# Two-layer block with experts: the first experts' weighted rows are added to the residual by an accumulating scatter instead of being stored and gathered

## The edit

The expert rows no longer go through a table in DRAM. The router writes into each token's row, behind its 256 values, the two weights (as difference and second), the first choice's expert and the token's number. The experts' stage reads these numbers (`know`), multiplies the finished rows by their weight on ScalarE (`scale`) and adds them to the residual with an indirect DMA that accumulates (`send`, four scatters of 123 rows an item, each item's after the last item's have arrived); empty rows go to spare rows behind the residual. Each expert's last row of each sequence is stored too (`store_last`), and the joining stage adds it, weighted, for missed choices by one product on TensorE per 128 tokens (`lay`, `tell`, `tell_low`, `make_up`). In the joining stage the heads' weights stand in TensorE and the tokens stream (`project`), the result is transposed back (`turn_back`), and ScalarE copies it out (`keep_heads`, `keep`).

```diff
--- before.py
+++ after.py
@@ -111,6 +111,10 @@
 CHUNK = 64
 EPS = 1e-5
 ZERO_ROWS = 5
+W_DIFF, W_SECOND, FIRST_E, NUMBER, SENT = D, D + 1, D + 2, D + 3, D + 4
 PARTS = ((0, 0), (0, 1), (1, 0))
...
@@ -457,7 +461,10 @@
                     sp.dma_start(res0[it.g * R:(it.g + 1) * R, :].rearrange("(t p) d -> p t d", p=P), res[it.g % RES][:]).then_inc(stored[it.g % RES], 16)
                 unrolled(DEPTH, ITEMS, (9, store), (4, empty))
-                sp.wait_ge(emptied, 16 * ITEMS)
+                whole = GR // ZERO_ROWS
+                sp.dma_start(res0[T:T + whole * ZERO_ROWS, :].rearrange("(p r) d -> p (r d)", r=ZERO_ROWS), zeros[0:whole, 0:ZERO_ROWS * D]).then_inc(emptied, 16)
+                sp.dma_start(res0[T + whole * ZERO_ROWS:T + GR, :], zeros[0:GR - whole * ZERO_ROWS, 0:D]).then_inc(emptied, 16)
+                sp.wait_ge(emptied, 16 * (ITEMS + 2))
                 for i in range(RES):
                     sp.wait_ge(stored[i], 16 * len(range(i, ITEMS, RES)))
...
@@ -774,7 +781,11 @@
                     done(v.tensor_tensor(chosen[k][:], bc(which_f[:, :, k:k + 1], [P, NT, experts]),
                                          bc(number[:].unsqueeze(1), [P, NT, experts]), ALU.is_equal))
                     count[k] = n[0]
+                if sent is not None:
+                    done(v.tensor_copy(sent[:, :, FIRST_E], which_f[:, :, 0]))
+                    done(v.tensor_scalar(sent[:, :, NUMBER], own[:, 0, :], 1.0 - trash, None, ALU.add))
                 for k in range(choices):
+                    over = overs[k]
                     dve.wait_ge(counted, k + 1)
                     per_tile = tot[:].rearrange("p (t e) -> p e t", e=experts)
...
+                    if miss is None:
+                        done(v.tensor_copy(picks[k].read[:], row[:]))
                     done(v.tensor_tensor(tmp[:] if choices == 1 else total[:], own[:, k, :], row[:], ALU.subtract))
                     settle()
                     t_ = tmp if choices == 1 else total
@@ -823,7 +835,20 @@
                     done(v.reciprocal(picks[0].weight[:], total[:]))
                     settle()
                     done(v.tensor_tensor(picks[1].weight[:], picks[0].weight[:], tmp[:], ALU.mult))
+                    settle()
+                    done(v.tensor_tensor(sent[:, :, W_DIFF], picks[0].weight[:], picks[1].weight[:], ALU.subtract))
+                    done(v.tensor_copy(sent[:, :, W_SECOND], picks[1].weight[:]))
+                    for k in range(2):
+                        done(v.tensor_tensor(overs[k][:], overs[k][:], picks[k].weight[:], ALU.mult))
+                    settle()
+                    for k, to in enumerate((place, miss)):
+                        done(v.tensor_tensor(to[:], chosen[k][:], bc(overs[k][:].unsqueeze(2), [P, NT, experts]), ALU.mult))
+                    settle()
+                    done(v.tensor_tensor(miss[:], miss[:], place[:], ALU.add))
                 else:
+                    over = overs[0]
                     done(v.tensor_reduce(total[:], rel[:], axis=AX, op=ALU.add))
...
     with ExitStack() as ctx:
...
+        HELD = 5
+        mine, others = sb("mine", [P, SUB]), sb("others", [P, SUB])
+        weight_of = sb("weight_of", [P, HELD, SUB]); number = sb("number", [P, SUB]); to_row = sb("to_row", [P, HELD, SUB], U32)
+        expert_no = sb("expert_no", [P, E0]); spare = sb("spare", [P, SUB])
         xt = [two("xt_hi", [P, KD, GR], F32R), two("xt_lo", [P, KD, GR], F32R)]
         gate = two("gate", [P, GR]); prod = two("prod", [P, GR]); act_f = two("act", [P, GR])
         ht = [sb("ht_hi", [P, HC, GR], F32R), sb("ht_lo", [P, HC, GR], F32R)]
-        out = two("out", [P, SUB, D])
+        out = two("out", [P, SUB, D]); scaled_out = two("scaled", [P, SUB, D])
         pA = [ps(f"pA{i}", [P, GR]) for i in range(2)]
         pH = [ps(f"pH{i}", [P, GR]) for i in range(2)]; pG = [ps(f"pG{i}", [P, GR]) for i in range(2)]
...
-                    sp.wait_ge(out_stored[it.s], it.q * 16 + 16)
-                    sp.sem_inc(freed.sem, 1)
-                def store(it):
-                    row = at_row(sp, it, GR)
-                    sp.wait_ge(added.sem, added.at(it.g))
-                    Carrier.carry(sp)
-                    sp.dma_start(out_buf[bass.ds(row, GR), :].rearrange("(p t) d -> p t d", t=SUB), out[it.s][0:GP]).then_inc(out_stored[it.s], 16)
+                def store_last(it):
+                    e, u, j = expert(sp, it)
+                    if j:
+                        place = j * CAP0 - 1 - j * GR
+                        row = e + (j - 1) * E0
+                        sp.wait_ge(added.sem, added.at(it.g))
+                        Carrier.carry(sp)
+                        sp.dma_start(last[bass.ds(row if isinstance(row, int) else sp.snap(row), 1), :],
+                                     out[it.s][place // SUB:place // SUB + 1, place % SUB, :]).then_inc(last_stored, 16)
+                def free_out(it):
+                    e, u, j = expert(sp, it)
+                    if j:
+                        sp.wait_ge(last_stored, it.turn * 128 + (u * 64 + j * 16))
+                    sp.sem_inc(out_free.sem, 1)
+                def arrive(it):
+                    sp.wait_ge(sent[it.s], it.q * (16 * SUB) + 16 * SUB)
+                    sp.sem_inc(arrived.sem, 1)
                 def next_weights(it):
                     e, u, j = expert(sp, it)
...
-                freed.open(sp)
-                pipelined(sp, 5, ITEMS, UN, (0, load_x), (2, store), (3, free), (1, next_weights))
+                for stage in (out_free, arrived):
+                    stage.open(sp)
+                pipelined(sp, 5, ITEMS, UN, (0, load_x), (2, store_last), (2, free_out), (1, next_weights), (3, arrive))
                 for s in range(2):
-                    sp.wait_ge(out_stored[s], 16 * E0 * PER // 2)
+                    sp.wait_ge(sent[s], 16 * SUB * ITEMS // 2)
+                sp.wait_ge(last_stored, 16 * BATCH * E0)
             @block.vector
...
+                def know(it):
+                    e, u, j = expert(dve, it)
+                    held = it.lane % HELD
+                    dve.wait_ge(x_loaded[it.s], it.q * 16 + 16)
+                    dve.wait_ge(known.sem, known.at(it.g - 1))
+                    col = lambda c: x_in[it.s][0:GP, :, c]
+                    v.scalar_tensor_tensor(out=mine[0:GP], in0=col(FIRST_E), scalar=expert_no[0:GP, bass.ds(e, 1)], in1=col(W_DIFF),
+                                           op0=ALU.is_equal, op1=ALU.mult).then_inc(known.sem, 1)
+                    v.scalar_tensor_tensor(out=others[0:GP], in0=col(NUMBER), scalar=0.0, in1=spare[0:GP], op0=ALU.is_equal, op1=ALU.mult).then_inc(known.sem, 1)
+                    dve.wait_ge(known.sem, known.at(it.g, 2))
+                    dve.wait_ge(arrived.sem, arrived.at(it.g - HELD))
+                    v.tensor_tensor(weight_of[0:GP, held, :], mine[0:GP], col(W_SECOND), ALU.add).then_inc(known.sem, 1)
+                    v.scalar_tensor_tensor(out=number[0:GP], in0=col(NUMBER), scalar=-1.0, in1=others[0:GP], op0=ALU.add, op1=ALU.add).then_inc(known.sem, 1)
+                    dve.wait_ge(known.sem, known.at(it.g, 4))
+                    v.tensor_copy(to_row[0:GP, held, :], number[0:GP]).then_inc(known.sem, 1)
                 def hidden(it):
                     e, u, j = expert(dve, it)
...
                         if half == 0:
-                            dve.wait_ge(freed.sem, freed.at(it.g - 2))
+                            dve.wait_ge(out_free.sem, out_free.at(it.g - 2))
+                            dve.wait_ge(scaled.sem, scaled.at(it.g - 2))
...
@@ -1111,11 +1177,23 @@
                     if 1 <= j <= 3 and (not isinstance(e, int) or e + 1 < E0):
                         split_low(1 - u, j - 1, it.turn * 6 + (u * 3 + 3 + j))
+                def send(it):
+                    pool.wait_ge(scaled.sem, scaled.at(it.g))
+                    Carrier.carry(pool)
+                    pool.wait_ge(arrived.sem, arrived.at(it.g - 1))
+                    Carrier.carry(pool)
+                    for t in range(SUB):
+                        pool.indirect_dma_start(res0[:, :], bass.IndirectOffsetOnAxis(ap=to_row[0:GP, it.lane % HELD, t:t + 1], axis=0),
+                                                scaled_out[it.s][0:GP, t, :], None, compute_op=ALU.add).then_inc(sent[it.s], 16)
+                p.iota(expert_no[:], [[1, E0]], base=0, channel_multiplier=0, allow_small_or_imprecise_dtypes=True).then_inc(numbers, 1)
+                p.iota(spare[:], [[1, SUB]], base=T + 1, channel_multiplier=SUB, allow_small_or_imprecise_dtypes=True).then_inc(numbers, 1)
                 pool.wait_ge(first_split, 3)
                 pool.sem_inc(w_low, 3)
                 for stage in (h_low,):
                     stage.open(pool)
-                pipelined(pool, 5, ITEMS, UN, (1, hidden), (1, next_weights))
+                pipelined(pool, 5, ITEMS, UN, (3, send), (1, hidden), (1, next_weights))
```

(152 more changed lines are left out.)

49 lines of the change are left out of this document (27 added, 22 removed).

## The program it belongs to

```python
def _get_expert_inputs(x, logits, expert_capacity):
    top_k_logits, expert_indices = jax.lax.top_k(logits, K)
    expert_probs = jax.nn.softmax(top_k_logits, axis=-1)
    one_hot = jax.nn.one_hot(ei, E, dtype=jnp.int32)
    pos = jnp.cumsum(one_hot, axis=0) * one_hot - 1
    ...
    expert_inputs = buf.at[ei.ravel(), pos.ravel()].add(xr)
    return (expert_probs, pos, ei, expert_inputs)
...
cap = int(LOAD_FACTOR * K * Tt // E)
h = jnp.einsum('eti,eih->eth', einp2, w_c_fc) + b_c_fc
g = jnp.einsum('eti,eih->eth', einp2, w_gate) + b_gate
o = jnp.einsum('eth,eho->eto', jax.nn.silu(h * g), w_c_proj) + b_c_proj
...
def collect(eo, i, p, pr):
    sel = eo[i, p]
    return jnp.sum(pr[..., None] * sel, axis=1)
```

## Where the time went without the edit

| | |
|---|---|
| time, median of 3 runs | 4019.13 us (4006.82 to 4019.66) |
| the profiled execution's own time | 4015.93 us |
| its span | 4013.8 us |
| granted TensorE clock, mean | 0.944 |
| busy PE, DVE, ACT, POOL | 90%, 60%, 44%, 49% |

### One profiled run, no edit

How to read it: one execution, slowest core, us unless ns; L and a number is a source line. 1 busy time by engine, 2 the same in 40 slices (tenths; PEclk the granted TensorE clock), 3 DMA queues, 4 the chain that set the end, 5 groups by cost and what they waited for, 6 DMA issues and landing times. The chain is left out here.

```text
span 4013.8 us, 66738 instructions
## 1 busy us (share of the span) xinstructions
PE 3613.7 (90%) x20878; PEld 3002.5 (75%) x20880; DVE 2399.1 (60%) x4707; ACT 1765.8 (44%) x3085; POOL 1962.4 (49%) x1599
## 2 busy tenths in 40 slices
PE   8699969999999999999463999999979889999998
PEld 8466658888888888888352777777769757777776
DVE  6388833333333333333687777777755567777776
ACT  1478723333333333333013566656633465555553
POOL 2488714333343333422672454555558745455453
PEclk9799979999999999999555999999999989999999
DMA  9133321111111111100682111111137612111211
GB/s 302 44 96 109 98 82 54 50 43 60 39 56 46 47 52 41 62 31 21 212 267 79 50 55 56 56 55 54 45 109 213 191 42 56 56 52 54 59 50 36
DMA packets 201058, 319.30 MB, mean 80 GB/s; under 512 B 21808, under 2 KB 143408, under 8 KB 200704
## 3 DMA queue, kind: packets, MB, share of 16 engines
q1 hardware_dynamic: 180800, 262.95, 20.8%
q0 software_dynamic: 18432, 50.36, 4.1%
q10 hardware_dynamic: 1600, 3.15, 0.2%
HBM read 179.59 MB, written 136.77 MB: 79 GB/s over the span
## 5 line engine op out<-in xcount | busy, mean ns | idle before, releaser
L1107 POOL TENSOR_TENSOR m_ht_lo<-m_act,m_ht_hi 128x492 fp32r<-128x492 f32 x320 | 400.5, 1252 | 859.0 <-DVE m_ht_hi L1057 859.0
L1143 ACT ACTIVATE m_gate<-m_pG,m_gate_bias 128x492 f32<-128x492 f32 x320 | 215.4, 673 | 905.6 <-PE m_pG L1192 886.1
L1063 DVE SCALAR_TENSOR_TENSOR m_prod<-m_pH,m_cols,m_gate 128x492 f32<-128x492 f32 x320 | 233.6, 730 | 575.5 <-ACT m_gate L1143 450.1
L1209 PE MATMUL m_pO<-m_w_hi,m_ht_hi 128*123 128x256 f32 x1280 | 362.0, 283 | 1.7 <-issue 1.5
L1209 PE MATMUL m_pO<-m_w_hi,m_ht_lo 128*123 128x256 f32 x1280 | 359.3, 281 | 0.0
L1209 PE MATMUL m_pO<-m_w_lo,m_ht_hi 128*123 128x256 f32 x1280 | 358.7, 280 | 0.0
L1814 POOL TENSOR_TENSOR mb_seg_hi<-mb_da_hi,mb_upto 128x1024 fp32r<-128x1024 f32 x64 | 121.0, 1890 | 362.9 <-DVE mb_yz L1940 354.3
L1814 POOL TENSOR_TENSOR mf_seg_hi<-mf_da_hi,mf_upto 128x1024 fp32r<-128x1024 f32 x64 | 121.0, 1890 | 347.4 <-DVE mf_yz L1940 338.9
L1192 PE MATMUL m_pH<-m_xt_hi,m_w_hi 128*128 128x492 f32 x640 | 246.2, 385 | 10.7 <-issue 10.7
L1192 PE MATMUL m_pH<-m_xt_lo,m_w_hi 128*128 128x492 f32 x640 | 247.7, 387 | 0.0
L1192 PE MATMUL m_pG<-m_xt_lo,m_w_hi 128*128 128x492 f32 x640 | 247.3, 386 | 0.0
(11 more groups left out here) (456 smaller groups left out, 10825.9 us busy)
## 6 DMA issues: line engine op xcount, KB each, us to landing
m_raw<-in_w_experts SPq DMA_DIRECT2D x32, 768.0 KB, 5.2
dram_buf<-zeros SPq DMA_DIRECT2D x41, 480.0 KB, 7.7
m_x_in<-dram_buf SPq DMA_DIRECT2D x40, 492.0 KB
dram_out<-m_out SPq DMA_DIRECT2D x40, 492.0 KB
dram_xt<-c_xt SPq DMA_DIRECT2D x32, 512.0 KB, 4.8
mf_xt<-dram_xt SPq DMA_DIRECT2D x64, 256.0 KB, 2.7
mb_xt<-dram_xt SPq DMA_DIRECT2D x64, 256.0 KB, 2.7
dram_buf<-zeros SPq DMA_DIRECT2D x32, 320.0 KB, 3.7
```

Source lines behind the costliest of these rows:

```text
L1063: v.scalar_tensor_tensor(out=prod[hc % 2][:], in0=pH[hc % 2][:], scalar=cols[:, 0, bass.ds(e, 1), hc:hc + 1].rearrange("p o c -> p (o c)") ...
L1107: p.tensor_tensor(ht[1][:, hc, :], act_f[hc % 2][:], ht[0][:, hc, :].bitcast(F32), ALU.subtract).then_inc(h_low.sem, 1)
L1143: a.activation(gate[hc % 2][:], pG[hc % 2][:], ACT.Identity, bias=gate_bias[u][:, hc:hc + 1]).then_inc(gated.sem, 1)
L1209: last = t_.matmul(pO[half][0:GP, t, :], ht[a][:, hc, sub * GP:(sub + 1) * GP], pj(b, u, hc), start=(t == 0 and hc == 0 and n == 0), stop= ...
```

## Timing with the edit

Run time went down by 0.85%.

| | before | changed |
|---|---|---|
| median | 4019.13 us (5 runs) | 3981.46 us (5 runs) |
| profiled span | 4013.8 us | 3983.9 us |
| granted TensorE clock, mean | 0.944 | 0.948 |

The ratio of changed to before is 0.9915, with a 95% interval of 0.9899 to 0.9931. One of the changed kernel's five runs took 4894.99 us at a granted clock of 0.684 and is not in the ratio, which compares fast runs only; the other four lie between 3978.14 and 3985.62 us.

What follows compares the result with a forecast made beforehand. The prediction took GpSimd to pace the joining stage, with TensorE fully busy in the experts' stage. A 42 us gain less 11 us of costs gave 31 us, so 4019 became about 3987 us, range 3963 to 4014 us.

Steps and rivals of the forecast that it cites:

- GpSimd paces the joining stage: Joining stage before the change: four gather issues and one power on GpSimd make 6.1 us per item of 256 tokens.
- VectorE is a close second, at about 5.5 us an item: Joining stage before the change: VectorE's work takes about 5.5 us an item, and it waits for GpSimd's power.
- With its shorter work VectorE needs 4.8 us an item with gaps: Joining stage after the change: VectorE's work falls to 4.3 us an item, 4.8 us with semaphore gaps.
- The gain forecast for the stage: Joining stage: 32 items falling from 6.1 to 4.8 us each gain 42 us.
- TensorE's new products keep it beside VectorE: Joining stage: 4.1 us of narrow products become 2 us, plus 1.5 us of small products and transposes; TensorE not over VectorE.
- The last item's scatters cost about 5 us more than its store: End of the experts' stage: scaling, scattering and awaiting the last item costs about 5 us more than its store.
- Router 3 us: Router: some added 512 wide operations cost 3 us.
- slower start of the joining stage 3 us: Start of the joining stage: filling the rows of missed choices delays it by 3 us.
- The scatters could hold back the experts' TensorE by 2 us an item: Experts' stage: scatters delay GpSimd's low parts, TensorE waits, 80 us lost, about 4068 us; chance of slower 0.11.

## Afterwards

### Why the forecast time was right and its terms were not

The main cause of the 38 us: in the joining stage an item of 256 tokens takes 4.05 us in place of 5.84 us, 55 us over the stage, because three limits stood close above one another and the change moved all three. GpSimd's four gathers an item held it at 5.84 us; with these alone gone VectorE held it at 5.12 us; with VectorE's work lighter too, but the heads' product in its old form, TensorE held it at 4.74 us. Some 19 us of this are paid back where the experts' stage ends, since the accumulating scatters are slow to issue and to arrive, and 7 us before that.

- **GpSimd paces the joining stage.** Right. With four gathers an item put back into the changed kernel an item took 5.62 us and the kernel 4044.56 us, 63 us more than the changed one. With the gathers turned into plain loads of as many bytes in the kernel before, an item took 5.12 us and the kernel 3990.06 us against 4017.3 us (13 runs of the kernel before, taken with the experiments); DMA moved 308 GB/s there against 269 GB/s before, so bandwidth was not the limit. The pace that the forecast put down to GpSimd, 6.1 us an item, was 0.3 us too high: it divides GpSimd's whole run of gathers by 32 items, those ahead of the first result included, where the results are 5.84 us apart.
- **VectorE is a close second, at about 5.5 us an item.** Right in kind, 0.4 us too high. The 5.5 us were the sum of its instructions' durations, which overlap (42.22 of 50 us busy is 4.9 us an item). With the gathers off GpSimd VectorE was busy for 94.09 of 100 us at 5.12 us an item.
- **With its shorter work VectorE needs 4.8 us an item with gaps.** Too high by 0.75 us: 4.05 us were measured, with VectorE busy for 46.42 of 50 us, that is 3.8 us an item. The forecast had added up 4.3 us of durations, which overlap by some 0.5 us, and half a microsecond for gaps, of which 0.3 us appeared. The gain forecast for the stage was 32 x 1.3 = 42 us and came to 31 x 1.79 = 55 us; the pace before, put 0.3 us too high, had made up for part of this miss.
- **TensorE's new products keep it beside VectorE.** Right (45.54 and 46.42 of 50 us busy), and needed. With the old product (tokens standing, twelve products of 48 columns) put back, TensorE was busy 92.22 of 100 us at the half clock, an item took 4.74 us and the kernel 4003.73 us. So without the standing weights the change would have kept 0.4% of its 0.9%. The page "TensorE: Matmul & The Clock Gate" of the Trainium skill, section "LDWEIGHTS (loading the stationary operand)", has the load of the standing operand grow with its columns; the trace agrees in direction for the heads' product, though not in proportion: its loads of 128 columns took 333 ns in the kernel before, its loads of 48 columns 197 ns in the changed one (medians, granted clock 0.50 and 0.53). But the loads for the transposes of the normalised rows, 128 columns too, took 226 ns in both, so here the columns alone do not set the recorded time of a load.
- **The last item's scatters cost about 5 us more than its store.** Wrong by a factor of four, the largest miss of all: 19.3 us. The forecast took one issue for about 1 us, as the gathers have it, and left out that each item waits for the arrival of the one before. The trace shows 8 us of this wait, 4 x 2.7 us of issues and 8.3 us to arrive. With scatters that only write, the stretch from the last expert rows to the next stage took 15.8 us in place of 30.3 us (11.0 us in the kernel before), and the kernel 3969.04 us. The page "DMA: Bandwidth & Descriptors" of the Trainium skill, section "Rules for kernel authors", says that an accumulating DMA reads its destination and writes it later, and that another write in between is lost, so the earlier DMA's semaphore must be waited for; the program does so, and the 8 us before the last item's scatters are this wait. What would happen without it was not tried.
- **Router 3 us, slower start of the joining stage 3 us.** The part up to the experts' last rows grew by 7.0 us, of which 1.6 us are there by the last store of the attention stage and 4.6 us by the first down product of the experts; the rest comes within the experts' stage, and it was not taken apart further. The start of the joining stage was not slower but 4.6 us faster, 14.1 us from its first DMA to the first centred rows in place of 18.7: filling in the rows of missed choices takes less time than the twelve gathers of three items that GpSimd had issued before its first power.
- **The scatters could hold back the experts' TensorE by 2 us an item.** They did not, though they take twice the time forecast (10.8 us of an item of 33 us, where the forecast had 5 of 37). TensorE was busy for 1298.20 of 1300 us with them and for 1298.28 in the kernel before, and the whole stage grew by 2.5 us, 0.06 us an item. The scatters mostly fall into the down products, when GpSimd has no low parts of rounded values to make, but not always: of GpSimd's 320 subtractions, 21 did not have to wait for their input, against none in the kernel before and none with scatters that only write. In one such item the scatters ended at 1382.7 us and the first low part at 1384.0 us, 2.5 us later than with scatters that only write. So the hold-up that the forecast feared is there, but it stops short of TensorE, which waited for a low part once in the whole stage, for 0.2 us, as in the kernel before.

That the forecast sum, 42 - 11 = 31 us, came near the measured 38 us (30 us in the profiled spans) was luck: two terms missed in opposite directions, 13 us of gain too little, and costs of 11 us where the account shows 7.0 + 19.3 - 4.6 + 3.7 = 25 us (the 3.7 us, from the joining stage's last items to the end of the program, are within what varies from run to run). The time says nothing about the terms; only the account by stretches does.

### What to carry to other kernels

When the engine that paces a stage is relieved, the gain is the distance to the next limit, so list the loads of all engines and relieve the close ones with it: here taking the gathers off GpSimd was worth 0.72 us an item alone, and 1.79 us together with less work on VectorE and a cheaper form of the product on TensorE. Work moved to idle time in a long stage still costs its full latency once, at the seam where the next stage waits for its last item: cost that chain by issue, wait for the one before, and arrival. A sum of instruction durations is an upper bound for an engine's busy time when they overlap; take the busy time of a window instead (VectorE: 5.5 us an item by the sum, 4.9 us by the window).

### What the runs showed of the hardware

**Accumulating scatters come in many more packets.** In the attention stage 112 plain scatters of 128 rows came in 5,376 packets, 48 each, before and after the change. In the experts' stage, between 600 and 1900 us, the software queue holds 152 scatters of 123 rows and nothing else: 672 packets each when they added and 192 each when they only wrote. These are its rows (packets, MB, share of 16 DMA engines), first of the changed kernel, then of the one with plain scatters:

```profile
q0 software_dynamic: 102144, 19.80, 14.6%
```

```profile
q0 software_dynamic: 29184, 19.48, 6.3%
```

Issue time goes the same way: 0.96 us for the attention stage's plain scatters of 128 rows (median), 1.40 us for plain ones of 123 rows, 2.41 us for adding ones. Whether the step from 0.96 to 1.40, and that from 48 to 192 packets, comes from the 123 rows or from another property of these scatters was not tried.

**VectorE's casts grow when they meet a GpSimd subtraction.** The 320 casts of high parts in the experts' stage kept their median of 0.41 us but took 203.6 us in place of 163.7 us in sum, with single ones of up to 1.95 us in place of 1.25. GpSimd's busy time is not what does it: with scatters that only write, GpSimd was busy for 695.94 of 1300 us, against 487.21 in the kernel before, and the casts took 163.7 us in sum as there. The growth comes with the accumulating scatters: where these end late, GpSimd's subtractions start late and run beside the next casts. In the changed kernel one cast started at 1382.37 and took 1.88 us beside a subtraction that ended at 1383.97, and the next took 0.79 us; with scatters that only write both took 0.41 us. A cast that meets a subtraction with either form of scatter is this one, which started at 1396.60 and ended at 1397.86, after the subtraction that ran from 1396.32 to 1397.58 (with scatters that only write it took 1.24 us):

```profile
1396.60 1.26 DVE L1121 CAST m_ht_hi<-m_act 128x492 fp32r<-128x492 f32 x1 [0.36 <-ACT m_act L1216]
```

```profile
1396.32 1.26 POOL L1173 TENSOR_TENSOR m_ht_lo<-m_act,m_ht_hi 128x492 fp32r<-128x492 f32 x1 [1.45 <-DVE m_ht_hi L1121]
```

The page "SBUF — State Buffer" of the Trainium skill, section "SBUF: two separate sides", says that VectorE and GpSimd share a pair of ports under an exclusive lock held for a whole instruction when VectorE works in a two-port mode; this overlap agrees with it, though no row shows the mode in which the cast ran. TensorE paces that stage and was busy for 1298.20 of 1300 us all the same.
